# Routed experts in a mixture-of-experts layer: 16-byte slot records, row gathers and a sum per token, in place of copied rows and an accumulating scatter

**Profiler page.** One profiled execution on the slowest core, in us unless ns is written; L12 is line 12 of the kernel. 1 busy time (PEld: TensorE's weight loads), 2 busy tenths in 40 slices (PEclk: granted clock), 3 DMA queues, 4 the chain that ended last, 5 costly groups with the idle time before them and its releaser, 6 DMA issues.

```text
span 2493.2 us, 35577 instructions; the slowest of 8 cores (2444.3 to 2493.2 us)
## 1 busy us (share of the span) xinstructions
PE 2023.1 (81%) x10849; PEld 963.3 (39%) x10849; DVE 647.0 (26%) x1544; ACT 1294.5 (52%) x1449; POOL 382.5 (15%) x442
## 2 busy tenths in 40 slices
PE   2888886679999999999999998778176676777674
PEld 1333332234443444444444444334034454445442
DVE  3433432212222222222222223433022121111111
ACT  1333400059998989999998998752002222222221
POOL 0000010001010101011010100001711333333332
PEclk9999999889999999999999999998588889999887
DMA  5544276855465666766665753222958878877896
GB/s 135 148 122 123 89 94 53 76 99 161 131 142 140 149 154 141 156 142 154 148 157 129 165 132 88 70 55 78 230 166 273 217 152 185 205 162 171 187 214 107
DMA packets 190881, 355.30 MB, mean 143 GB/s; under 512 B 53688, under 2 KB 130008, under 8 KB 185784
## 3 DMA queue, kind: packets, MB, share of 16 engines
q0 software_dynamic: 49232, 214.33, 40.8%
q1 hardware_dynamic: 141472, 138.70, 22.7%
HBM read 321.46 MB, written 196.64 MB: 208 GB/s over the span
## 4 chain that ended last, share of the span: by engine, by line
PE 37%; DMA 29%; ACT 15%; issue 10%; DVE 4%; DVEq 1%; another core or an unknown queue 1%; POOL 1%; ACTq 1%; SPq 1%; POOLq 0%
PE S L520 20%; DMA out<-r,gid 17%; ACT r L1160 14%; PE PVt L520 14%; DMA v_hbm<-r 7%; PE MISC L520 2%; DMA rp_hbm<-r 2%; DMA r<-rp_hbm 1%; POOL out L512 1%; DMA r<-wbf_hbm,r 1%; DVE r L854 1%; PE MISC L590 1%; DVE r L814 1%; DMA ovr_sb<-ovr 1%
## 5 line engine op out<-in xcount | busy, mean ns | idle before, releaser
L520 PE MATMUL S<-r 98*128 98x512 bf16 (+2 forms) x5464 | 1305.2, 369 | 242.3 <-DVE r L1087 149.1
L1160 ACT ACTIVATE r<-S 128x1024 bf16<-128x1024 f32 x1024 | 999.1, 1022 | 103.3 <-PE S L520 80.5
L520 PE MATMUL PVt<-r 128*65 128x512 bf16 (+1 forms) x2680 | 764.5, 385 | 88.0 <-issue 39.2
L520 PEld LDWEIGHTS S<-r 128*128 128x128 bf16 (+1 forms) x5464 | 502.3, 103 | 816.6 <-issue 534.2
L520 PEld LDWEIGHTS PVt<-r 128*65 128x65 bf16 (+1 forms) x2680 | 276.5, 109 | 358.5 <-issue 124.0
L512 POOL DMA_INDIRECT out<-r,gid x94 | 147.3, 1567 | 366.3 <-DMA out<-r,gid 321.8
L845 DVE TENSOR_TENSOR r<-MISC,brb 128x257 bf16<-128x257 f32 x256 | 109.4, 428 | 308.2 <-PE MISC L520 307.0
L1191 ACT ACTIVATE r<-S 128x512 bf16<-128x512 f32 x94 | 56.1, 597 | 225.6 <-PE S L520 216.1
L1207 ACT ACTIVATE r<-S,gte 128x1024 f32<-128x1024 f32 x47 | 52.3, 1113 | 189.0 <-DMA out<-r,gid 151.6
L1183 ACT COPY r<-MISC 128x1024 bf16<-128x1024 bf16 x47 | 47.6, 1012 | 149.1 <-PE MISC L731 149.1
L1075 DVE TENSOR_TENSOR gtm<-r 128x32 f32<-128x32 f32 x47 | 9.0, 192 | 428.4 <-DMA out<-r,gid 417.7
(11 more groups left out here) (147 smaller groups left out, 965.2 us busy)
## 6 DMA issues: line engine op xcount, KB each, us to landing
wbf_hbm<-wall POOLq DMA_DIRECT2D x64, 512.0 KB, 7.0
rp_hbm<-r SPq DMA_DIRECT2D x62, 512.0 KB, 4.9
xd_hbm<-slot POOLq DMA_DIRECT2D x47, 530.0 KB, 6.0
r<-xd_hbm SPq DMA_DIRECT2D x47, 530.0 KB
r<-rp_hbm SPq DMA_DIRECT2D x62, 384.0 KB, 4.6
r<-x SPq DMA_DIRECT2D x32, 512.0 KB, 3.9
v_hbm<-r SPq DMA_DIRECT2D x32, 260.0 KB, 10.4
k_hbm<-r SPq DMA_DIRECT2D x64, 128.0 KB, 1.9
```

The lines of the kernel that those rows point to most:

```text
L520: return E.matmul(dst, lhsT, rhs, start=start, stop=stop, skip_group_check=True)
L1160: E.activation(pt[n % 4], SC[n % 2][:, :], AF.Exp).then_inc(s["ex"], 1)
```

**Old kernel.**

| | before |
|---|---|
| timed runs | 2512.6, 2521.01, 2617.72 us; median 2521.01 us |
| profiled execution | 2494.7 us |
| span of its slowest core (core 1) | 2493.2 us |
| spans of the eight cores | 2444.3 to 2493.2 us |
| TensorE busy (matmul) | 2023.1 us, 81% |
| ScalarE busy | 1294.5 us, 52% |
| VectorE busy | 647.0 us, 26% |
| GpSimd busy | 382.5 us, 15% |
| DMA moved | 355.30 MB, mean 143 GB/s |
| share of the accumulations (`out<-r,gid`) in the chain that ended last | 17% of the span |

**Reference program.**

```
probs = softmax(xt @ router_w.T)                    # 16 experts
topk_p, topk_i = top_k(probs, 4)
gate = zeros.at[token, topk_i].add(topk_p)
up_r = einsum('th,reh->tre', xt, routed_up)         # 1024 -> 512
act = gelu(up_r) * gate
routed = einsum('tre,rhe->th', act, routed_down)    # 512 -> 1024
out = x + shared + routed
```

**Modification.** Nothing of the attention, the router or the shared experts' arithmetic changes. For the routed experts:

- There are up to 79 tiles of 128 slots, in four lanes of 20. A slot is a record of 16 bytes: token, result row (4 x token + k), gate. GpSimd scatters 64 x 128 records; SyncE then loads all of them into SBUF in one DMA. Unused slots hold indices out of bounds, which the indirect DMAs skip.
- A tile's rows are gathered from the normalized rows in HBM (`xr_hbm`) by one indirect DMA of 128 rows of 2 KB.
- The up product has the slots as output rows (8 matmuls with 512 columns); its activation is then transposed (4 transposes) and copied by VectorE for the down product (8 matmuls with 512 columns).
- A tile's scaled result, 128 rows of 4 KB, is written by one indirect DMA, without accumulation, to rows of its own in `yk_hbm` (2048 x 4 rows). No tile waits for another's writes except for its buffer (three buffers).
- Behind the last tile, SyncE loads `yk_hbm` back, 16 loads of 2 MB, VectorE adds the four rows of each token to the result kept in SBUF (64 additions of 128x1024 float32), and the sum is stored to `out`.
- The weights of lanes 0 and 1 go to other buffers and are asked for during the record scatter. The early fills of `xd_hbm` (47 DMAs) are gone.

```diff
-        for t in range(16):
-            E.wait_ge(rgl[t % 5], 16 * (t // 5 + 1))
-            for k in range(4):
-                E.indirect_dma_start(out=xd_hbm.ap()[:, :],
-                                     out_offset=bass.IndirectOffsetOnAxis(ap=pos[:, 4 * t + k:4 * t + k + 1], axis=0),
-                                     in_=ring[t % 5].bitcast(I32), in_offset=None).then_inc(sc[t % 5], 16)
...
+        def rows(j):
+            t = tile_of(JOBS[j])
+            if j >= 3:
+                E.wait_ge(s["tm2"], j - 2)
+            else:
+                E.wait_ge(s["dm"], 8)
+            E.indirect_dma_start(out=xd[j % 3], out_offset=None, in_=xr_hbm.ap()[:, :],
+                                 in_offset=bass.IndirectOffsetOnAxis(ap=reca[:, 4 * t:4 * t + 1], axis=0),
+                                 bounds_check=last_x, oob_is_err=False).then_inc(xdl[j % 3], 16)
+
+        def results(j):
+            t = tile_of(JOBS[j])
+            E.wait_ge(s["yv"], j + 1)
+            E.wait_ge(s["ya"], j + 1)
+            E.indirect_dma_start(out=yk_hbm.ap()[:, :],
+                                 out_offset=bass.IndirectOffsetOnAxis(ap=reca[:, 4 * t + 1:4 * t + 2], axis=0),
+                                 in_=yb[j % 3], in_offset=None, bounds_check=last_y,
+                                 oob_is_err=False).then_inc(ys[j % 3], 16)
+
+        for c in range(64):
+            E.indirect_dma_start(out=rec_hbm.ap()[:, :],
+                                 out_offset=bass.IndirectOffsetOnAxis(ap=pos[:, c:c + 1], axis=0),
+                                 in_=recs[:, 4 * c:4 * c + 4], in_offset=None).then_inc(s["rcs"], 16)
+            if c in (40, 44):
+                weights(c // 4 - 10)
+        E.wait_ge(s["rcl"], 16)
+        E.wait_ge(s["xrd"], 16 * 16)
+        for j in range(3):
+            rows(j)
+        weights(2)
+        weights(3)
+        for j in range(len(JOBS)):
+            if j + 3 < len(JOBS):
+                rows(j + 3)
+            results(j)
+            if j + 4 < len(JOBS):
                 weights(j + 4)
-            if j:
-                E.wait_ge(sa[(j - 1) % 2], 32 * ((j - 1) // 2 + 1))
-            for half in range(2):
-                E.wait_ge(s["yv" if half == 0 else "ya"], j + 1)
-                E.indirect_dma_start(out=out_d.ap()[:, :],
-                                     out_offset=bass.IndirectOffsetOnAxis(
-                                         ap=gid[:, (j % 4) * 2 + half:(j % 4) * 2 + half + 1], axis=0),
-                                     in_=yb[j % 2][half], in_offset=None, compute_op=ALU.add).then_inc(sa[j % 2], 16)
...
+        E.wait_ge(s["rcs"], 16 * 64)
+        E.dma_start(out=reca.rearrange("p (a b) -> p a b", a=NTILE),
+                    in_=bass.AP(rec_hbm, 0, [[4, 128], [512, NTILE], [1, 4]])).then_inc(s["rcl"], 16)
+        for j in range(len(JOBS)):
+            E.wait_ge(ys[j % 3], 16 * (j // 3 + 1))
+        for t in range(16):
+            if t < 4:
+                E.wait_ge(s["dm2"], 2 * len(JOBS))
+            else:
+                E.wait_ge(s["fin"], t - 3)
+            E.dma_start(out=yin[t % 4], in_=bass.AP(yk_hbm, t * 128 * 4096, [[4096, 128], [1, 4096]])).then_inc(
+                yl[t % 4], 16)
+            if t >= 2:
+                E.wait_ge(s["fin"], t - 1)
+                E.dma_start(out=out_d.ap()[(t - 2) * 128:(t - 1) * 128, :], in_=h_t[t - 2]).then_inc(s["sto"], 16)
...
+            for c in range(8):
+                op = mm(S0[:, (j % 2) * 512:(j % 2 + 1) * 512], xdt[j % 2][:, c * 128:(c + 1) * 128],
+                        wb[j % 4][:, c * 512:(c + 1) * 512], c == 0, c == 7)
+            op.then_inc(s["um2"], 1)
+
+        def turn_act(j):
+            E.wait_ge(s["gl2"], j + 1)
+            if j >= 2:
+                E.wait_ge(s["tav"], j - 1)
+            dst = S1[:, (j % 2) * 512:(j % 2) * 512 + 256].bitcast(BF16)
+            for c in range(4):
+                op = E.transpose(dst[:, c * 128:(c + 1) * 128], ac2[j % 2][:, c * 128:(c + 1) * 128], iden[:, :])
+            op.then_inc(s["ta2"], 1)
...
+        for t in range(16):
+            E.wait_ge(yl[t % 4], 16 * (t // 4 + 1))
+            for k in range(4):
+                E.tensor_add(h_t[t], h_t[t], yin[t % 4][:, k * 1024:(k + 1) * 1024])
+                op = E.drain()
+            op.then_inc(s["fin"], 1)
```

More of the change, by code:

```diff
@@ L20 @@
 MSLACK = 24.0
-ROW = 1060
-NTILE = 47
-SLOTS = NTILE * 256
+NTILE = 79
 SKIP = 1 << 20
@@ L117, in build_program @@
     rp_hbm = nc.dram_tensor("rp_hbm", [2, 8, 128, 512], BF16)
-    xr_hbm = nc.dram_tensor("xr_hbm", [NQ, ROW // 2], I32)
-    xd_hbm = nc.dram_tensor("xd_hbm", [SLOTS, ROW // 2], I32)
+    xr_hbm = nc.dram_tensor("xr_hbm", [NQ, D], BF16)
+    rec_hbm = nc.dram_tensor("rec_hbm", [NTILE * 128, 4], I32)
+    yk_hbm = nc.dram_tensor("yk_hbm", [NQ * 4, D], F32)
     wbf_hbm = nc.dram_tensor("wbf_hbm", [NE * 128, 8192], BF16)
@@ L202, in build_program @@
     act = [r4[:, b * 4096:(b + 1) * 4096] for b in range(4)]
-    ring = [r4[:, 16384 + ROW * i:16384 + ROW * (i + 1)] for i in range(5)]
-    tail = r4[:, 21684:22260].bitcast(F32)
     rf = lambda off, n: f32v(r7, 2 * off, n)
     pr_ = rf(0, 256)
-    gt_ = rf(256, 256)
-    mk_ = r7[:, 1024:1280]
+    mk_ = r7[:, 512:768]
     mx_ = rf(640, 128)
@@ L214, in build_program @@
     vl_ = rf(2048, 256)
[L215 to L227, removed]
+    pd_ = rf(2304, 1280)
+    pos = r7[:, 2 * 3584:2 * 3648].bitcast(I32)
+    te_ = rf(3648, 128)
+    idw = r7[:, 2 * 3776:2 * 3856].bitcast(I32)
+    idf = rf(3856, 80)
+    ef_ = rf(3936, 80)
+    recs = r7[:, 10240:10752].bitcast(I32)
+    reca = r7[:, 10752:10752 + 8 * NTILE].bitcast(I32)
+    recg = r7[:, 10752:10752 + 8 * NTILE].bitcast(F32)
+    wb = [r3, r8, r2[:, 0:8192], r2[:, 8192:16384]]
+    xd = [r4[:, 1024 * i:1024 * (i + 1)] for i in range(3)]
+    xdt = [r4[:, 4096 + 1024 * i:5120 + 1024 * i] for i in range(2)]
+    ac2 = [r4[:, 6144 + 512 * i:6656 + 512 * i] for i in range(2)]
+    act_t = [r4[:, 7168 + 512 * i:7680 + 512 * i] for i in range(2)]
+    yb = [f32v(r4, 8192 + 2048 * i, 1024) for i in range(3)]
+    yin = [f32v(r3, 0, 4096), f32v(r8, 0, 4096), f32v(r2, 0, 4096), f32v(r2, 8192, 4096)]
     names = ("cst gcs wkl wql wvl zax ini wrm wrr xnv mvd sdd tpd xev kmm kev sqv nmm nrk nrq c1a c1b auxd axs "
              "vmm vev qkm ex pvm pvc otm epm epd rpm rpv bov st2 rs2 lxn ltm xtv xrd "
-             "um gl dm dvd lgm lgr exr mkv rkm psv sto tls tld xdi wcs w0l w1l odz "
-             "tm2 xda xdv um2 gl2 dm2 ya yv ggv k0l r0s r0t b0l rpf").split()
+             "um gl dm dvd lgm lgr exr mkv rkm psv sto rci rcl rcs wcs w0l w1l "
+             "tm2 xdv um2 gl2 ta2 tav dm2 ya yv fin k0l r0s r0t b0l rpf").split()
     s = {n: es.enter_context(nc.semaphore("s_" + n)) for n in names}
@@ L270, in wait_rp_store @@
             E.wait_ge(rps[g], 16 * B)
-    tile_of = lambda j: (j % 4) * 12 + j // 4
+    tile_of = lambda j: (j % 4) * 20 + j // 4
+    JOBS = [j for j in range(80) if tile_of(j) < NTILE]
     def sync_program(E):
@@ L290, in sync_program @@
             E.dma_start(out=dst, in_=src).then_inc(s["cst"], 16)
-        for dst, src in ((utri[:, :], utri_i.ap()), (io16[:, :], io16_i.ap()), (io48[:, :], io48_i.ap()),
-                         (io8[:, :], io8_i.ap()), (pcol[:, :], pcol_i.ap()), (tid[:, :], tid_i.ap())):
+        for dst, src in ((utri[:, :], utri_i.ap()), (io16[:, :], io16_i.ap()), (io80[:, :], io80_i.ap()),
+                         (iox[:, :], iox_i.ap()), (pcol[:, :], pcol_i.ap())):
             E.dma_start(out=dst, in_=src).then_inc(s["gcs"], 16)
@@ L352, in sync_program @@
-        for t in range(16):
[L353 to L366, removed]
+            E.dma_start(out=xr_hbm.ap()[t * 128:(t + 1) * 128, :], in_=xrs).then_inc(s["xrd"], 16)
@@ L367, in sync_program @@
+        for t in range(14, 16):
+            E.wait_ge(s["fin"], t + 1)
+            E.dma_start(out=out_d.ap()[t * 128:(t + 1) * 128, :], in_=h_t[t]).then_inc(s["sto"], 16)
         E.wait_ge(s["sto"], 16 * 16)
-        E.wait_ge(s["odz"], 16 * 2)
-        for i in range(2):
-            E.wait_ge(sa[i], 32 * len(range(i, NTILE, 2)))
     def gpsimd_program(E):
@@ L449, in cast, with record_init @@
                         in_=wall_i.ap()[(e + 2) * 128:(e + 3) * 128, q * 2048:(q + 1) * 2048]).then_inc(s["wcs"], 16)
-        def slots(i):
-            E.dma_start(out=xd_hbm.ap()[i * 256:(i + 1) * 256, :], in_=slot_i.ap()).then_inc(s["xdi"], 16)
+        def record_init(q):
+            if q == 0:
+                E.dma_start(out=bass.AP(rec_hbm, 0, [[4, 128], [512, NTILE], [1, 4]]),
+                            in_=bass.AP(pad_i, 0, [[4 * NTILE, 128], [4, NTILE], [1, 4]])).then_inc(s["rci"], 16)
+            else:
+                E.wait_ge(rps[1], 16 * 31)
+                E.dma_start(out=recs, in_=rec_i.ap()).then_inc(s["rci"], 16)
         def shared0(q):
@@ L468, in gpsimd_program @@
                          (n + 84 + 12 * h, v_load, (ch, h))]
```

(162 more changed lines are left out.)

82 lines of the change are left out of this document (23 added, 59 removed).

**Outcome.** New time over old: 1.0214, so slower.

| | before | after |
|---|---|---|
| median of the timed runs | 2536.05 us (4 runs) | 2597.77 us (4 runs) |
| ratio to the kernel before, 95% interval | | 1.0214 (1.0131 to 1.0296) |
| span of the slowest core (core 1) | 2493.2 us | 2571.3 us |
| spans of the eight cores | 2444.3 to 2493.2 us | 2498.2 to 2571.3 us |
| TensorE busy | 2023.1 us | 1982.2 us |

The account below looks back on a forecast made before the run. The prediction took the accumulating write, awaited by each next tile, as the limit. Front 1855 + loop 435 + tail 135 = 2425 us of span against 2493, so 2452 us from 2521 us, range 2375 to 2550.

Parts of the forecast that it names:

- The limit before: Routed loop before: each 12.6 us tile bound by the accumulating write, 9 to 13 us, awaited by the next; TensorE needs 8.5.
- The loop's term: Changed routed loop: 4.6 us of TensorE a tile, 5.5 us with stalls and a less than perfect clock, 435 us.
- The tail's term: Behind the loop: 34 MB read back and 8 MB stored, 135 us with waits; VectorE's 80 us of additions hide behind it.
- The front's term: Up to the first routed product: 1855 us instead of 1903 us, with record scatters 80 us, record load 20 to 50 us.
- The way to the other side: Routed loop: weight loads and gathers in one queue starve TensorE to 6.7 us a tile, tail 150 us; about 2570 us, slower.

**Why the prediction was wrong.**

The prediction said 2452 us (2375 to 2550) and faster with a chance of 0.58; the measured median was 2597.77 us, 2.1% slower by the ratio. The main cause: the change pays 132.6 us for a tail, reading 34 MB back and adding them with TensorE idle, and the routed loop that was to pay for it gained 53 us and not 155, since TensorE waited 137 us for row gathers. In spans, the forecast of 2425 us missed the measured 2571.3 us by 146 us: the loop 102 too little, the stages ahead of it 47 too little, the tail 2 too much.

**The limit before: right.** The forecast named as the limit the accumulating write that the next tile must await. With the change that wait is gone from the chain.

**The loop's term: wrong, and the step that failed.** It was put at 5.5 us a tile, 435 us; it measured 537.0 us on the slowest core, 6.8 us a tile. TensorE's 4.6 us a tile was right: it was busy 373.5 us in the loop, 4.7 us a tile. The term that failed is the 0.9 us a tile added for stalls and the clock, 72 us in all. It was a guess from no row, and TensorE's idle time alone was 163 us, 2.1 us a tile. The order of the issues, which the diff shows, spoke against it. GpSimd asks for a tile's rows only three tiles ahead, behind the results it must wait for and behind the weights; TensorE takes the next tile's transposes ahead of the present tile's down product, so a late gather also delays the results and with them the next gather. With the gathers issued seven tiles ahead and nothing else changed, the kernel went from a ratio of 1.0214 to 1.0026, and the stretch from the first routed copy to the first addition of the tail from 549.0 to 478.1 us on core 1. That is still about 5.9 us a tile, above the forecast's 5.5. With the weight reloads left out instead, the waits on gathers fell from 137 to 66 us and the longest from 9.4 to 4.4 us. So about half of the waiting comes with the weight loads, and half is the gather's own latency behind a late issue. Whether the weight loads delay a gather by their place in the queue or by the engines that they share with it, no run separates.

The Trainium skill, in DMA: Bandwidth & Descriptors, section "Two DMAs through the same engine are not ordered", says that descriptors within one queue of one DMA engine start in order. These traces agree as far as they go: a gather issued 1.3 us after a weight load took 9.4 us to land and let TensorE wait 5.2 us, and without reloads no such wait passed 4.4 us inside the loop of core 1.

A long wait also costs clock behind it: the product after the wait of 5.2 us took 3.62 us at a granted clock of 0.50, the lower of the two levels (1.2 and 2.4 GHz), and 1.89 us otherwise. But this is no loss against the kernel before: the mean granted clock of the whole loop was 0.89 there and 0.89 here.

**The tail's term: right.** Forecast 135 us, measured 132.6 us, at 325 GB/s with the DMA engines at 1.00 in its middle; VectorE's additions hid behind it as forecast. With the loads and additions left out, the stretch behind the last tile was 26.5 us and the kernel's time 0.9888 of the kernel before; by the ratios the tail is worth 82 us, by the profiles 106.

**The front's term: wrong by 47 us.** The first routed product was put at 1855 us and came at 1901.7 us. The last wait for a store and for the weights did go, as forecast: from the last exponential of the attention to the first product it took 223 us and not 245. No row of the kernel before showed the record load, put at 20 to 50 us; it took 9 to 14 us on cores 4 to 7. But two things were missed.
- Attention ended 21 us later (the last exponential started at 1678.6 us against 1657.5 us), of which 16 us lie between its first and last exponential. The filler of the records goes as 10,112 pieces of 16 bytes; it took 34 us to land, loads for the attention that share the DMA engines took 25 to 39 us, and TensorE stood still for 25.9 us. Written as 128 rows of 1,264 bytes it landed in 3.0 us and the attention was as short as before. Together with the deeper gathers it brought the ratio to 0.9943, 0.8% below that of the gathers alone. The forecast had counted no cost for this DMA, since it runs where the DMA engines of the kernel before were about 60% busy.
- The forecast took the scatters and the record load for the path to the first product. On core 1 it was TensorE's shared down product: it stood still four times for 21 to 29 us while GpSimd issued scatters (in the kernel before as well) and then needed 49 us. With the scatters held back until it was done, its additions spanned 54 us and not 119. The change keeps the 64 scatters, so it kept the stall. What it costs is seen beside cores 4 to 7 of the same execution, which had no stall: from the last exponential to the first routed copy they took 177 to 182 us, cores 0 to 3 took 214 to 222 us. There the forecast's path held, and the first routed copy came at 1846 to 1871 us.

The Trainium skill, in DMA: Bandwidth & Descriptors, section "Specifications", puts the least transfer for full rate at 512 bytes. Here 158 KB took 34.1 us in pieces of 16 bytes and 3.0 us in pieces of 1,264, so the trace agrees.

**The way to the other side: named, and in the loop it is what happened.** The sentence on gathers and weights in one queue starving TensorE to 6.7 us a tile gave 2544 us of span; the loop measured 6.8 us a tile, and the span 2571.3 us. That the sum came so near is partly luck, as its tail of 150 us was 17 too dear and its front of 1865 us was 37 too cheap. Its time of 2570 us is 1.9% above 2521 us, at the border between "within 2%" (0.27) and "slower by over 2%" (0.15). More weight lay on faster, although nothing in the sum had checked how far ahead a gather is issued.

**What stays open.** With both repairs (the filler in long rows and the gathers seven tiles ahead) the slowest core still takes 490 us from its first routed copy to the first addition of the tail, against 363 us of TensorE's work. Waits for the weights (30 to 69 us) and, mostly on one half of the cores, late VectorE copies are seen there. What delays those copies wasn't isolated, nor why the scatters stall VectorE on one half of the cores.

**What to carry to other kernels.**

A chain of accumulating writes that is replaced by private places must pay for the reading back, and that price can be told beforehand: bytes over the rate of that stage. The gain is certain only when each transfer is issued early enough for its own latency and for all that stands before it in its queue, so count the tiles between issue and use, and check what the issuing engine waits for in between. Filler and tables laid out in small pieces are to be written in the longest runs that both sides allow, even off the critical path: other loads share the engines that they occupy.

**What the runs showed of the hardware that was not expected.**

- A single DMA of 0.16 MB in 16-byte pieces, issued in a stage in which the DMA engines were about 60% busy in the kernel before, delayed other loads by tens of microseconds: a load of 384 KB took 38.8 us against a median of 4.7 us.
- While GpSimd issued indirect scatters without a pause (0.97 us each, 0.27 us between), VectorE's additions on core 1 came one in about 22 us, though the DMA engines were 3% busy (1753 to 1805 us); the other cores of that half stalled likewise. On the other four they came at their normal pace, 32 in 54 us. With the scatters held back until the additions were done, these took 54 us on all of cores 0 to 3. On another chip it was the other half of the cores.
- In the routed loop too, mostly on the half of the cores that had the stalls, VectorE's copies started late with the releaser called "remote": on the slowest core with both repairs up to 6.9 us at a time and 113 us in total, on cores 4 to 7 of the changed kernel never.
